# Projecting six of eight rows inside the attention loop instead of ahead of it

## The edit

Only rows 0 and 1 are projected ahead of attention. During the eight pairs of row b, row b + 2 is projected in a PSUM bank of its own: in pair 0 the transposed row, in pairs 1 to 4 one of four products for Q and K each, in pairs 5 and 6 V. ScalarE copies each product out, VectorE subtracts, GpSimd makes the middle and the low part, and the parts go to DRAM. To free that bank, the output transposes take a turn in the maxima's ring and the transposed maxima one among the exponents' banks.

```diff
+        ROWS_FIRST = 2
+        def over_first_rows(body):
+            for s in range(ROWS_FIRST):
+                body(0, s, s + 1 < ROWS_FIRST)
-        EXP_BANK, RING, PV_BANK, OT_BANK = (0, 1, 2), (3, 4, 5), 6, 7
+        EXP_BANK, RING, PV_BANK, SIDE_BANK = (0, 1, 2), (3, 4, 5), 6, 7
+        EXP_ORDER = (0, 1, 2, 3, 4, 5, 6, 7, 8, "maxima", 9)
+        RING_ORDER = (0, 1, "outputs") + tuple(range(2, MT))
...
+                def row_rest(b, i):                     # GpSimd, after the mask of group 1
+                    pool.wait_ge(s_side_free, SIDE * b + i + 2)
+                    link(nc.gpsimd.tensor_copy(row_parts[:, i, 1, :], row_res[:, :]))
+                    nc.gpsimd.tensor_tensor(row_parts[:, i, slot(i, 2), :], row_res[:, :], row_parts[:, i, 1, :],
+                                            ALU.subtract).then_inc(s_row_low, 1)
...
                             if j == 1 and pair_at(b, p, -2):      # TensorE
-                                out_transpose(pair_at(b, p, -2))
+                                ring_free(pe, b, p, "outputs")
+                                out_transpose(pair_at(b, p, -2), ring_bank(p, "outputs"))
+                            if j == 1 and side_row(b) and 1 <= p < SIDE:
+                                side(b, p)
+                            if j == 8 and side_row(b) and p == 0:
+                                side(b, 0)
                             if j == 8 and rows_ahead:
-                                max_transpose(rows_ahead)
+                                exp_free(pe, b, p, "maxima")
+                                max_transpose(rows_ahead, exp_bank(p, "maxima"))
...
+                def side(b, u):                         # ScalarE, after piece 1 (piece 8 in pair 0)
+                    act.wait_ge(s_side, SIDE * b + u + 1)
+                    bank = psum[:, SIDE_BANK, :]
+                    if u == 0:
+                        nc.scalar.copy(xn_t[:, 0, :], bank).then_inc(s_side_free, 1)
+                    elif u < 5:
+                        nc.scalar.copy(row_parts[:, u - 1, slot(u - 1, 0), :], bank).then_inc(s_row_hi, 1)
+                    else:
+                        for a in range(2):
+                            ins = nc.scalar.copy(v_out[:, 0, :, 2 * (u - 5) + a, :, 0:2 * DH], ...)
...
+                def row_residual(b, i):                 # VectorE, in piece 2 of pairs 1 to 4
+                    dve.wait_ge(s_row_hi, 4 * b + i + 1)
+                    nc.vector.tensor_tensor(row_res[:, :], psum[:, SIDE_BANK, :], row_parts[:, i, slot(i, 0), :],
+                                            ALU.subtract).then_inc(s_side_free, 1)
...
+                        if p == 0 and side_row(b):      # VectorE, start of the row
+                            normed_row(b + ROWS_FIRST, 0)
```

More of the change, by code:

```diff
@@ L120, in program @@
         v_out = stacks.enter_context(nc.sbuf_tensor("v_out", [P, 2, PAIRS, QB, 2, HV], F32))
+        xn = stacks.enter_context(nc.sbuf_tensor("xn", [P, 2, QB, D], F32))
+        xn_t = stacks.enter_context(nc.sbuf_tensor("xn_t", [P, 2, N], F32))
+        row_parts = stacks.enter_context(nc.sbuf_tensor("row_parts", [P, 4, 3, N], BF16))
+        row_res = stacks.enter_context(nc.sbuf_tensor("row_res", [P, N], F32))
         probs_flat = stacks.enter_context(nc.sbuf_tensor("probs", [P, 2 * GROUPS * 2 * N], F32))
@@ L278, in program @@
         QK_OUT = 2 * 2 * 3 * 16
+        ROWS_FIRST = 2
+        PART_OUT = 3 * 16
+        s_part_out = [sem(f"s_part_out{i}") for i in range(4)]
+        s_value_out = sem("s_value_out")
+        s_sp_go = sem("s_sp_go")
+        s_side = sem("s_side")
+        s_side_free = sem("s_side_free")
+        s_row_hi = sem("s_row_hi")
+        s_row_low = sem("s_row_low")
+        s_row_mid = sem("s_row_mid")
         EARLY_LOADS = 2
@@ L282, in written @@
         def written(sp, b):
-            if isinstance(b, int) and b < 2:
+            if isinstance(b, int) and b < ROWS_FIRST:
                 sp.wait_ge(s_qk_out[b], QK_OUT)
@@ L287, in written @@
             else:
-                for s in range(2):
-                    sp.wait_ge(s_qk_out[s], QK_OUT * B // 2)
-                    sp.wait_ge(s_v_out[s], 16 * B // 2)
+                sp.sem_inc(s_sp_go, 1)
+                for i in range(4):
+                    sp.wait_ge(s_part_out[i], PART_OUT * (b - 1))
+                    sp.sem_inc(s_sp_go, 1)
+                sp.wait_ge(s_value_out, 16 * (b - 1))
+                sp.sem_inc(s_sp_go, 1)
         def load(sp, at):
@@ L307, in positive, with normed_row @@
             return not isinstance(count, int) or count > 0
[L309 to L317, removed]
+        def normed_row(b, s):
+            for t in range(QB):
+                i = b * QB + t
+                m, r = (mv[:, i, 0:1], rs[:, i:i + 1]) if isinstance(i, int) else \
+                    (mv[:, i, 0:1], rs[:, bass.ds(i, 1)])
+                nc.vector.tensor_scalar(xn[:, s, t, :], x[:, i, :], m, r,
+                                        ALU.subtract, ALU.mult).then_inc(s_xn, 1)
+        def over_first_rows(body):
+            for s in range(ROWS_FIRST):
+                body(0, s, s + 1 < ROWS_FIRST)
         with ExitStack() as local:
@@ L338, in body @@
                                                 ALU.subtract).then_inc(s_low, 1)
-                over_row_pairs(pool, body)
+                over_first_rows(body)
             @block.vector
             def _(dve):
[L343 to L349, removed]
                 def body(j, s, more):
@@ L355, in body @@
                             dve.wait_ge(s_xt, b)
-                        normed(b + 1, 1 - s)
+                        normed_row(b + 1, 1 - s)
                     for i in range(4):
@@ L379, in _ @@
                 link = dve_chain(dve)
-                normed(0, 0)
-                over_row_pairs(dve, body)
+                normed_row(0, 0)
+                over_first_rows(body)
                 dve.wait_ge(s_w, 16 * len(small_inputs))
@@ L423, in _ @@
                 transposed(0, 0)
-                over_row_pairs(pe, body)
+                over_first_rows(body)
             @block.scalar
@@ L453, in _ @@
                 copied(0, 0)
-                over_row_pairs(act, body)
+                over_first_rows(body)
                 act.wait_ge(s_stat, 3)
@@ L483, in body @@
                       .then_inc(s_v_out[s], 16)
-                over_row_pairs(sp, body)
+                over_first_rows(body)
         s_vload = [sem(f"s_vload{p}") for p in range(PAIRS)]
@@ L552, in normed_heads @@
             return engine.tensor_tensor(a, a, r[:, :, :, None].to_broadcast([P, QB, H, 2 * DH]), ALU.mult)
-        EXP_BANK, RING, PV_BANK, OT_BANK = (0, 1, 2), (3, 4, 5), 6, 7
+        EXP_BANK, RING, PV_BANK, SIDE_BANK = (0, 1, 2), (3, 4, 5), 6, 7
+        SIDE = 7
         MAX_AHEAD = 3
@@ L570, in program, with ring_banks, last_user @@
         HEADS_AT = 3
[L572 to L578, removed]
+        EXP_ORDER = (0, 1, 2, 3, 4, 5, 6, 7, 8, "maxima", 9)
+        RING_ORDER = (0, 1, "outputs") + tuple(range(2, MT))
+        def ring_banks(count):
+            pairs_left = -count % 3
+            return [i % 3 if i < count - 2 * pairs_left else (i - count) % 2 for i in range(count)]
+        def last_user(order, present, b, p, entry):
+            banks = ring_banks(len(order) * PAIRS)
+            place = len(order) * p + order.index(entry)
+            row, at = (1 if not isinstance(b, int) else b), place
+            bank, first = banks[place], row
+            while True:
+                at -= 1
+                if at < 0:
+                    row, at = row - 1, at + len(banks)
+                if row < 0:
+                    return None
+                if banks[at] == bank and present(row, at // len(order), order[at % len(order)]):
+                    return b + (row - first), at // len(order), order[at % len(order)]
@@ new lines, in exp_bank, with exp_present, exp_free @@
+        def exp_bank(p, entry):
+            return EXP_BANK[ring_banks(len(EXP_ORDER) * PAIRS)[len(EXP_ORDER) * p + EXP_ORDER.index(entry)]]
+        def exp_present(row, p, entry):
+            return entry != "maxima" or PAIRS * row + p + ROWS_AHEAD < PAIRS * B
+        def exp_free(pe, b, p, entry):
+            last = last_user(EXP_ORDER, exp_present, b, p, entry)
+            if last:
+                row, pair, user = last
+                n = PAIRS * row + pair
+                if user == "maxima":
+                    pe.wait_ge(s_mtc, n + ROWS_AHEAD + 1)
+                else:
+                    pe.wait_ge(s_prob, PIECES * n + user + 1)
@@ new lines, in ring_bank, with ring_present, ring_free @@
+        def ring_bank(p, entry):
+            return RING[ring_banks(len(RING_ORDER) * PAIRS)[len(RING_ORDER) * p + RING_ORDER.index(entry)]]
+        def ring_present(row, p, entry):
+            n = PAIRS * row + p
+            return n >= 2 if entry == "outputs" else n + MAX_AHEAD < PAIRS * B
```

(151 more changed lines are left out.)

7 lines of the change are left out of this document (2 added, 5 removed).

## The program it belongs to

```python
xn = layernorm(X)                                  # (8, 512, 128)
Q, K, V = (split_heads(xn @ W.T) for W in (W_q, W_k, W_v))   # each W is 256 x 128
A1 = where(causal, Q1 @ K1.T / sqrt(8), -inf)      # 512 x 512 for each of 16 heads
A2 = where(causal, Q2 @ K2.T / sqrt(8), -inf)
O = (softmax(A1) - lam * softmax(A2)) @ V
x = X + layernorm(rms(O) @ W_o.T)
x = x + layernorm(ffn_with_routing(layernorm(x)))
```

## Baseline

| what | value |
|---|---|
| median of 3 runs | 886.59 us |
| profiled execution | 884.21 us, span 882.4 us |
| TensorE, VectorE, ScalarE, GpSimd busy | 702.9, 692.6, 543.7, 399.4 us |
| first matrix product of a projection | starts at 23.1 us |
| last write of a row to DRAM issued | 102.69 us |
| first instruction of attention (clearing a PSUM bank, L956) | 103.92 us |
| granted TensorE clock, 104 to 130 us | 0.50 |
| written for each row: Q and K 384, 256 and 128 KB twice each; V | 3,072 KB; 544 KB |

### One profiled run, no edit

How to read it: one execution, slowest core, us unless ns; L and a number is a source line. 1 busy time by engine, 2 the same in 40 slices (tenths; PEclk the granted TensorE clock), 3 DMA queues, 4 the chain that set the end, 5 groups by cost and what they waited for, 6 DMA issues and landing times. The chain is left out here.

```text
span 882.4 us, 24386 instructions
## 1 busy us (share of the span) xinstructions
PE 702.9 (80%) x7456; PEld 415.7 (47%) x7456; DVE 692.6 (78%) x1787; ACT 543.7 (62%) x1009; POOL 399.4 (45%) x975
## 2 busy tenths in 40 slices
PE   1867399999989989998998998999987756498910
PEld 1434265555545544554554554555542752366700
DVE  6674587889878877886986896889861589688997
ACT  1654126777757776775775775777776455477514
POOL 4464224556545554553653554555546322001143
PEclk9998658999989998997997997999989788699955
DMA  4799941221221221221221222122000000000003
GB/s 125 272 405 408 377 99 42 67 62 51 68 69 45 60 54 45 66 67 34 58 66 46 58 58 64 45 67 53 21 2 2 1 1 0 1 1 0 2 0 95
DMA packets 67658, 67.38 MB, mean 76 GB/s; under 512 B 10017, under 2 KB 58210, under 8 KB 67554
## 3 DMA queue, kind: packets, MB, share of 16 engines
q1 hardware_dynamic: 67554, 65.90, 23.8%
HBM read 33.23 MB, written 31.72 MB: 74 GB/s over the span
## 5 line engine op out<-in xcount | busy, mean ns | idle before, releaser
L906 DVE TENSOR_REDUCE nmax<-psum 128x1 f32<-128x512 f32 (+3 forms) x768 | 408.9, 593 | 79.8 <-PE psum L750 78.8
L877 ACT ACTIVATE probs<-psum 128x512 f32<-128x512 f32 x640 | 347.9, 597 | 156.7 <-PE psum L778 155.0
L683 POOL TENSOR_SCALAR_AFFINE_SELECT probs<-probs 128x256 f32<-128x256 f32 (+1 forms) x448 | 188.1, 440 | 220.3 <-ACT probs L877 220.1
L746 PE MATMUL psum<-k_st,q_st 48*128 48x512 bf16 (+3 forms) x1024 | 267.3, 319 | 15.4 <-DVE psum L956 13.8
L778 PE MATMUL psum<-q_st,k_st 51*128 51x512 bf16 (+3 forms) x1024 | 220.0, 311 | 22.4 <-issue 16.6
L748 PE MATMUL psum<-diag_r,diag_l 64*128 64x128 bf16 x1024 | 209.8, 227 | 0.0
L750 PE MATMUL psum<-diag_r,diag_l 64*128 64x64 bf16 x1024 | 187.2, 195 | 0.0
L795 PE MATMUL psum<-probs,v_aug 128*17 128x512 f32 (+3 forms) x2048 | 171.8, 456 | 1.2 <-POOL probs L683 1.2
L750 PEld LDWEIGHTS psum<-diag_r,diag_l 64*128 64x128 bf16 x1024 | 102.8, 101 | 42.8 <-issue 7.6
L778 PEld LDWEIGHTS psum<-q_st,k_st 51*128 51x128 bf16 x1024 | 70.0, 96 | 91.2 <-ACT probs L877 41.8
L748 PEld LDWEIGHTS psum<-diag_r,diag_l 64*128 64x128 bf16 x1024 | 100.4, 98 | 7.7 <-issue 1.1
(11 more groups left out here) (159 smaller groups left out, 875.0 us busy)
## 6 DMA issues: line engine op xcount, KB each, us to landing
q_st<-q_scratch SPq DMA_DIRECT2D x128, 96.0 KB, 2.3
k_st<-k_scratch SPq DMA_DIRECT2D x128, 96.0 KB, 2.4
q_scratch<-probs SPq DMA_DIRECT2D x16, 384.0 KB, 4.3
k_scratch<-probs SPq DMA_DIRECT2D x16, 384.0 KB, 4.1
v_scratch<-v_out SPq DMA_DIRECT2D x8, 544.0 KB, 5.5
v_aug<-v_scratch SPq DMA_DIRECT2D x64, 68.0 KB, 1.9
q_scratch<-probs SPq DMA_DIRECT2D x16, 256.0 KB, 4.3
k_scratch<-probs SPq DMA_DIRECT2D x16, 256.0 KB, 4.1
```

What stands on the lines that cost most here:

```text
L683: ins = nc.gpsimd.affine_select(out=v, in_=v, compare_op=ALU.is_ge, fill=0.0, base=0, pattern=[[0, v.shape[1]], [1, P]], channel_multiplie ...
L746: nc.tensor.matmul(bank[:, a * w:(a + 1) * w], q_st[r0:r0 + KR, s, qb * P:w], k_st[r0:r0 + KR, s, 0:w], start=True, stop=False)
L877: nc.scalar.activation(probs[:, p % 2, g, j % 2], psum[:, exp_bank(p, j), :], ACT.Exp, scale=SCALE).then_inc(s_prob, 1)
L906: nc.vector.tensor_reduce(nmax[:, p % 2, qb, combos[0]:combos[-1] + 1:2], bank[:, 0:len(combos) * w].rearrange("p (a n) -> p a n", n=w), A ...
```

## Timing with the edit

The kernel now needs 3.3% more time.

The changed kernel takes 914.42 us (median of 4 runs) where the one before takes 886.48 us in the same comparison: a ratio of 1.033, 95% interval 1.0278 to 1.0382. The profiled execution has a span of 912.6 us instead of 882.4, so 30.2 us are to be explained.

The account below looks back on a forecast made before the run. It took the DMA write of split rows to bound the front and TensorE to bound attention; -54 (front) + 39 (projection) + 9 (waits) - 10 (bank no longer shared) = -16 us gave 870 us, range 850 to 888.

Parts of the forecast that it names:

- new waits of 9 us: Inside attention: new waits in the ring and the exponent banks, 1.5 us a row, 9 us in all.
- The gain that was counted: Inside attention: output transposes no longer share a bank with the maxima; half of 64 pairs' worth, 10 us, won.
- The front: Ahead of attention: six rows fewer to write take away 54 us, so attention starts near 48 us instead of 103.9.
- the sum: Whole kernel: -54 + 39 + 9 - 10 = -16 us, with the slow clock at attention's start left as it is.
- The projection inside the pairs: Inside attention, on TensorE: 6.5 us a row, 39 us for six rows, none of it hidden.
- The other side: Inside attention: VectorE and GpSimd hold the ring, each of six rows 10 us longer, 920 us; slower by over 0.3%: 0.14.
- VectorE over 90% busy: Inside attention: about 5 us more work a row of some 70 us brings VectorE over 90% busy.

## Looking back

### Why the prediction was wrong

**Main cause.** The change took 3.3% longer because of what was done to free a PSUM bank for the projection: the output transposes joined the ring of three banks for the maxima, and the transposed maxima joined the three banks for the exponents. With these bank turns alone, and every row projected ahead as before, the kernel took 955.55 us against 884.96. With the projection inside the pairs but the old bank turns, it took 871.61 us, 13.4 us less than the kernel before, where the change takes 27.9 us more. Along the 30.2 us between the two profiled executions: the pairs start 50.1 us earlier (54 expected), the projection costs 37.6 us (39 expected), the bank turns on top of it 41.3 (9 of waits less 10 of gain expected), and the end 1.4.

**The step that failed: new waits of 9 us, against 10 us won.** I counted 1.5 us a row for six rows as the cost of the shared turns, and as a gain that the output transposes no longer share a bank with the maxima, whose copy held TensorE for 13.9 us in 400. Together that was -1 us. Over 61 of attention's 64 pairs, from the second pair's copy of the maxima to the last but one, the turns cost 66.8 us when they act alone and 41.3 us on top of the projection. They cost in nearly every pair of all eight rows, not in six rows: 8.79 us where it was 8.06 even in four pairs of row 6, beside which nothing is projected, at a granted clock of 1.00 in both kernels. I looked at what a user leaves behind, a shared bank, and not at what it brings into a ring. A maxima bank is free after one VectorE reduction (about 0.6 us on average); the outputs' bank is free only after a reciprocal, a product and the normalisation. In one pair of the changed kernel the last of these started at 600.49 us and took 0.42, and TensorE started its next maxima product at 600.97, after waiting 0.36 us. Likewise a bank of exponents is free after one 0.60 us instruction, while the maxima's copy stands behind two of them in ScalarE's order. That it is the length of a turn that costs, and not merely that one more user shares three banks, is read from these waits; no run added a user with a short turn.

**The gain that was counted did not show.** I had counted 10 us as won because the output transposes no longer wait for the copied maxima. With only the output transposes moved into the ring (903.63 us), that wait is gone and a pair is 0.25 us longer: TensorE reached the next bank sooner and waited there, 0.36 us where the old wait was 0.36. No run ended the old wait without adding a user to a ring, so what it is worth alone stays open. A wait on the engine that sets the pace is only won if the next one in its order is later than the time won.

**The front: right, 4 us too much.** I expected 54 us from six rows fewer ahead of attention, and attention's start near 48 us; it starts at 53.79 us, and the pairs come 50.1 us earlier. The clock there stayed at 0.50, as it was left in the sum.

**The projection inside the pairs: 39 us expected, 37.6 measured, partly by luck.** With the old bank turns the 61 pairs take 37.6 us more. The six rows with a projection account for 44 us: 0.98 us in each of six pairs of a row, and 1.2 to 2.2 us where the row begins. That is 7.4 us a row where I took 6.5. Against it stands a saving that I had not counted: one row fewer runs inside the loop, and one passage from row to row takes 8.38 us instead of 15.15. That the projection does not hide holds there. In the change it is hidden in part: a plain pair inside a row with the new bank turns takes 8.87 us without a projection and 9.52 with a product for Q or K, 0.65 more and not 0.98. The 61 pairs took 593.4 us without the projection and 605.5 us with it, 12.1 us more. Part of its work fills time in which TensorE waited for banks: in three pairs with a projection (523 to 551 us) TensorE's matrix work never waits for the outputs' bank, and in the pair after them, which has none, it waits 0.36 us for it again. So the two costs don't add: 66.8 + 37.6 = 104.4 us apart, 78.9 us together.

**The other side.** As the strongest way to slower I named VectorE and GpSimd holding the ring by the projection's work, with 920 us. The time was near by luck, the reason was not: the rings are held without any of that work. Nor was VectorE over 90% busy, as I expected: it was busy 77.8 us of 100, less than the 85 of before.

**Row ends.** Where row 6 passes to row 7, outside the loop, ScalarE's copies of the maxima in the two pairs are 12.28 us apart in the change and 8.38 in the kernel before. The last turns of the row alternate between two banks, and a score product waits 1.16 us for the copied maxima; then the clock falls. The changed kernel's timeline, then its windows (columns: stretch, length, busy us and count of PE, PEld, DVE, ACT and POOL, granted clock, DMA share, GB/s):

```profile
634.76 0.37 PE L875 MATMUL psum<-q_st,k_st 51*128 51x512 bf16 x1 [1.16 <-ACT nrow L984]
```

```profile
634.00:637.00 3.00, 2.24 (x18) 1.44 (x19) 1.55 (x5) 2.17 (x5) 2.18 (x8) 0.90 0.01 2
637.00:640.00 3.00, 2.85 (x15) 0.75 (x16) 2.31 (x5) 0.73 (x2) 0.60 (x2) 0.50 0.40 97
640.00:643.00 3.00, 3.00 (x38) 1.56 (x34) 1.57 (x3) 1.57 (x3) 0.52 (x2) 0.50 0.23 65
643.00:646.00 3.00, 2.74 (x47) 1.58 (x39) 1.70 (x5) 1.60 (x4) 1.08 (x4) 0.96 0.00 0
```

After the stretch in which TensorE was busy 2.24 us of 3, it is granted 0.50 (1.2 GHz) for the next 6 us, and 0.96, nearly the full 2.4 GHz, after that. In the kernel before, the same passage was at 1.00 throughout (612 to 622 us). That the short waits bring the fall is read from this order of events; no run took them away one by one.

The Trainium skill's page "TensorE: Matmul & The Clock Gate", section "A second HAM failure mode: psum-queue depth-cycling", describes a kernel that cycles through PSUM banks, in which TensorE idles briefly between groups of matmuls and its clock swings between the two levels. The trace agrees in part: at this row's end there are some 6 us at 0.50 behind waits for banks, but the four pairs of 8.79 us, with waits of 0.39, 0.23 and 0.36 us in each, stayed at 1.00.

The Trainium skill's page "Perfetto Trace Analysis", section "Optimization Strategy", says that the same gap repeating on the engine that should be saturated can mean too little PSUM for the next tile; the trace agrees, with 0.36 us before the same maxima product in each of the four pairs of 8.79 us.

### What to carry to other kernels

Before a new user joins a rotation of buffers, compare how long it holds its turn, from the first write to the last read, with the turns of the others; in a fixed order, a slow holder can stall the engine that wants the same bank a full turn later, on every lap, as the 0.36 us before the same product in each pair did here. When a buffer must be found for extra work, first look for a time slot in the least used one: here bank 7 had room between two users, and sharing it made the same idea 1.5% faster than the kernel before instead of 3.3% slower. A wait that vanishes from the pacing engine's list is not won until the next wait in its order has been looked at.

### What was not expected of the hardware

With the bank turns alone and every row projected ahead, five of the 61 pairs took 10.3 to 10.4 us instead of 8.8 to 8.9. The first of them still has the low clock from attention's start; the other four have a mean granted clock of 0.83 to 0.84. In one of these TensorE was busy 1.61, 1.76 and 1.64 us of three stretches of 2 us (162 to 168 us), in the last of which and in the next the granted clock was 0.59 and 0.56, and 1.00 right after. The low clock came there without any long pause of the engine: its longest waits were 0.39, 0.23 and 0.36 us. Other pairs with the same waits (557 to 584 us) kept 1.00, and what sets these four apart stays open.
